# Two graph layers on one core: the second layer a slot later, and a new order of work on all engines

**Profiler page.** The page is one execution under the profiler, slowest core; times in us unless marked ns, Lnnn a source line. Parts: engine busy times, 40 slices in busy tenths (PEclk is TensorE's granted clock), DMA queues, the critical chain, the costliest instruction groups (busy, mean ns, idle before and its releaser), DMA issues.

```text
span 2348.9 us, 53256 instructions
## 1 busy us (share of the span) xinstructions
PE 2060.3 (88%) x16580; PEld 1316.6 (56%) x16580; DVE 1812.4 (77%) x4289; ACT 1601.3 (68%) x4370; POOL 1422.0 (61%) x1422
## 2 busy tenths in 40 slices
PE   4698989989999899898998998989989989899974
PEld 3455655555556555565565565655655556556541
DVE  4677788788787887877878878778788787887864
ACT  2466677676776776767777767677777676777763
POOL 0356666666666666665666666656666666566662
PEclk9799999999999999999999999999999999999996
DMA  4567666666666666667666666667666666666651
GB/s 144 129 146 149 154 155 156 150 160 152 154 161 155 144 160 156 152 153 162 150 156 153 159 148 161 153 152 160 155 145 158 157 152 154 160 153 153 146 113 45
DMA packets 676049, 350.77 MB, mean 149 GB/s; under 512 B 558256, under 2 KB 574640, under 8 KB 676016
## 3 DMA queue, kind: packets, MB, share of 16 engines
q1 hardware_dynamic: 676016, 350.36, 65.0%
HBM read 81.79 MB, written 33.55 MB: 49 GB/s over the span
## 4 chain that ended last, share of the span: by engine, by line
DVE 25%; issue 19%; POOL 17%; PE 17%; DMA 10%; ACT 8%; SPq 2%; DVEq 1%; POOLq 1%; ACTq 0%
DMA h2T<-h_parts 10%; POOL probs L453 4%; POOL p_parts L458 4%; ACT h L724 4%; PE ps_whh L497 3%; DVE h_parts L819 3%; POOL rstd L465 3%; PE ps_whh L498 3%; PE ps_whh L500 3%; PE ps_o L497 3%; PE ps_o L498 3%; PE ps_o L500 3%; DVE exp_h L981 2%; DVE wh_lo L821 2%; DVE x L957 2%
## 5 line engine op out<-in xcount | busy, mean ns | idle before, releaser
L425 POOL TENSOR_TENSOR qk_lo<-qk,qk_hi 128x512 f16<-128x512 f32 x256 | 306.5, 1216 | 347.6 <-DVE qk_hi L828 347.6
L690 ACT ACTIVATE probs<-probs,neg_max 128x128 f32<-128x128 f32 x1024 | 395.4, 396 | 3.1 <-DVE neg_max L903 3.1
L497 PE MATMUL ps_whh<-w1T_lo,h2T 128*128 128x512 f16 x512 | 199.6, 390 | 198.1 <-DMA h2T<-h_parts 198.1
L434 POOL TENSOR_TENSOR rstd<-var_eps,minus_half 128x1 f32<-128x1 f32 x128 | 70.5, 551 | 433.0 <-DVE var_eps L835 404.6
L458 POOL TENSOR_TENSOR p_parts<-probs,p_parts 128x512 f16<-128x512 f32 x256 | 292.4, 1163 | 1.7 <-ACT p_parts L710 1.7
L453 POOL TENSOR_TENSOR probs<-probs,row_inv_scaled 128x512 f32<-128x512 f32 x256 | 261.1, 1041 | 19.3 <-DVE row_inv_scaled L942 6.6
L710 ACT ACTIVATE p_parts<-probs 128x512 f16<-128x512 f32 x256 | 161.1, 630 | 152.3 <-POOL probs L453 152.3
L724 ACT ACTIVATE h<-x,shift,rstd 128x512 f32<-128x512 f32 x128 | 104.1, 813 | 233.6 <-DVE shift L840 233.6
L671 ACT ACTIVATE h<-x_norm,shift,rstd 128x512 f32<-128x512 f32 x128 | 104.2, 814 | 193.8 <-DVE shift L840 193.8
L864 DVE SCALAR_TENSOR_TENSOR leaky<-ps_v_edge,edge_relu 128x128 f32<-128x128 f32 x128 | 37.4, 292 | 234.0 <-ACT edge_relu L654 234.0
L840 DVE TENSOR_SCALAR shift<-mean_var,rstd 128x1 f32<-128x1 f32 x256 | 54.8, 214 | 192.9 <-POOL rstd L434 123.6
(11 more groups left out here) (159 smaller groups left out, 6576.4 us busy)
## 6 DMA issues: line engine op xcount, KB each, us to landing
x_norm<-in_x SPq DMA_DIRECT2D x128, 256.0 KB, 2.9
x_res<-in_x SPq DMA_DIRECT2D x128, 256.0 KB, 2.7
k_hi_hi<-qk_hi SPq DMA_DIRECT2D x256, 128.0 KB, 3.0
k_lo_lo<-qk_lo SPq DMA_DIRECT2D x256, 128.0 KB, 2.8
out<-y SPq DMA_DIRECT2D x128, 256.0 KB, 2.2
q_hi_lo<-qk_hi SPq DMA_DIRECT2D x128, 128.0 KB, 3.0
q_hi_lo<-qk_lo SPq DMA_DIRECT2D x128, 128.0 KB, 3.0
adj_sb<-in_adj SPq DMA_DIRECT2D x128, 64.0 KB, 1.8
```

The lines of the kernel that those rows point to most:

```text
L425: nc.gpsimd.tensor_tensor(qk_lo[:, t % 2, f0:f0 + 2], qk[:, f0:f0 + 2], qk_hi[:, t % 2, f0:f0 + 2], ALU.subtract).then_inc(done, 1)
L497: pe.matmul(dst, a_hi(c), b_lo(c), start=(c == 0), stop=False)
L690: ins = nc.scalar.activation(probs[:, u % 2, h], probs[:, u % 2, h], ACT.Exp, bias=neg_max[:, u % 2, h:h + 1], accum_out=row_sum[:, u % 2, ...
```

**Old kernel.**

| what | before |
|---|---|
| time, median of 3 runs (range) | 2348.52 us (2348.5 to 2348.58) |
| profiled execution: time / span | 2350.69 / 2348.9 us |
| busy: PE / DVE / ACT / POOL | 88% / 77% / 68% / 61% |
| mean granted TensorE clock | 0.981 |
| DMA: moved / busy share of 16 engines | 350.36 MB / 65.0% |
| transposes from issue to landing, median: h1T / pT / h2T | 3.5 / 4.4 / 3.1 us |
| DVE low part of h (128x512), mean of one | 0.678 us |
| DVE in one slot near 1200 us: x2 / statistics / barred / aggregate / var_eps | 0.75 / 0.69 / 0.22 / 0.17 / 0.15 us |

**Reference program.**

```python
# layer 0: attention of 8 heads of 64
h = relu(layernorm(x))
q, k, v = h @ Wq.T + bq, h @ Wk.T + bk, h @ Wv.T + bv
scores = (q @ k.T) * 64 ** -0.5 * (2 * adj)      # per head
ctx = softmax(scores, axis=-1) @ v
x = x + ctx @ Wo.T + bo
# layer 1: graph attention
h = relu(layernorm(x))
Wh = h @ W
e = leaky_relu(Wh @ a[:512] + (Wh @ a[512:]).T, 0.2)
att = softmax(where(adj > 0.5, e, -9e15), axis=1)
x = x + elu(att @ Wh)
```

**Change tried.**

- Layer two runs one slot later: the product with W and the edges are those of graph t-3 (t-2 before), the rest those of t-4 (t-3 before); there is one slot more at the end.
- Every engine gets a new order of work within a slot. The kernel is written as small functions that `slot` calls in order.
- The scores read qk_hi and qk_lo in place: per head three matmuls of 64 rows instead of two of 128, heads in the upper and the lower 64 rows taken in turn. The stacking copies by DMA are gone, and qk_hi and qk_lo have a second buffer.
- The host hands over the weights transposed and the biases as columns; the transposes of the weights on TensorE are gone, and the largest absolute value is spread by TensorE and VectorE, not by GpSimd.
- The high part of the second layer's attention (att_hi) is made by ScalarE, not VectorE.

```diff
-FIRST_SLOT, LOOP_SLOT = -4, 5
+FIRST_SLOT, LOOP_SLOT = -4, 6
...
-        qk_hi = sb("qk_hi", [P, 2, C, 2 * S], F16)
-        qk_lo = sb("qk_lo", [P, 2, C, 2 * S], F16)
-        q_hi_lo = sb("q_hi_lo", [P, 2, HC, C, 2 * S], F16)
-        k_hi_hi = sb("k_hi_hi", [P, 2, HC, C, 2 * S], F16)
-        k_lo_lo = sb("k_lo_lo", [P, 2, HC, C, 2 * S], F16)
+        qk_hi = sb("qk_hi", [P, 2, 2, C, 2 * S], F16)
+        qk_lo = sb("qk_lo", [P, 2, 2, C, 2 * S], F16)
...
         # SyncE
+            def turn_h1(t):
                 u = t + 4
                 if has(u):
                     s0 = (u % 2) * S
                     sp.dma_start_transpose(h1T[:, u // 2 % 2, :, :, s0:s0 + S].rearrange("p h c s -> p (h c) s"),
                                            h1_parts[:, u % 2].rearrange("p h e -> p (h e)"))\
                       .then_inc(h1_turned[u % 2], 16)
+            def slot(t):
+                probs_split(t)
+                load_x_norm(t)
+                turn_probs(t)
+                store_y(t)
+                h2_split(t)
+                load_adj(t)
+                turn_h2(t)
+                h1_split(t)
+                load_x_res(t)
+                turn_h1(t)
...
         # GpSimd
+            def slot(t):
+                rstd_1(t)
+                x_and_bias(t)
+                qk_low_b(t)
+                probs_over_sum(t)
+                att_low(t)
+                qk_low_a(t)
+                probs_low(t, 0)
+                rstd_2(t)
+                probs_low(t, 1)
+                result(t)
...
         # TensorE
+            def pair_turned(t):
+                if pair_ahead(t):
+                    pair = (t // 2 + 1) * 2
+                    for j in range(2):
+                        pe.wait_ge(h1_turned[j], n(16 * (pair // 2 + 1), 32))
...
+            def scores(t):
...
+                    for f in range(C):
+                        for step, (q_part, k_part) in enumerate(((qk_hi, qk_lo), (qk_lo, qk_hi), (qk_hi, qk_hi))):
+                            for r in range(HC):
+                                rows, at = slice(r * D, (r + 1) * D), place(f * HC + r) * S
+                                mm = pe.matmul(ps_s[:, at:at + S], q_part[rows, buf, 1, f, s0:s0 + S],
+                                               k_part[rows, buf, 0, f, s0:s0 + S], start=(step == 0),
+                                               stop=(step == 2))
...
+            def slot(t):
+                pair_turned(t)
+                project_qk(t, 2, qk_b_psum, qk_b_made)
+                scores(t)
+                wh_product(t)
+                project_qk(t, 0, qk_a_psum, qk_a_made)
+                context(t)
+                values(t)
+                o_product(t)
+                h_product(t)
+                edges(t)
...
         # ScalarE
+            def slot(t):
+                edges_relu(t)
+                evacuate_qk(t, 2, qk_b_psum, qk_b_lo_made, qk_b_made)
+                wh_high(t)
+                scores_exp(t)
+                context_high(t)
+                edges_exp(t)
+                evacuate_qk(t, 0, qk_a_psum, qk_a_lo_made, qk_a_made)
+                values_high(t)
+                att_high(t)
+                probs_high(t, 0)
+                norm_1(t)
+                probs_high(t, 1)
+                elu_parts(t)
+                norm_2(t)
...
         # VectorE
+            def h1_low(t):
                 u = t + 4
                 if has(u):
                     dve.wait_ge(h1_hi_made, n(u + 1))
                     split_low(h1_parts[:, u % 2, 1], h1[:], h1_parts[:, u % 2, 0], h1_lo_made)
...
+            def slot(t):
+                scores_mask(t)
+                norm_1_stats(t)
+                norm_1_stats_done(t)
+                times_a(t, 0)
+                variance(t + 4, 0, aggr1, var1)
+                edges_leaky(t)
+                h2_low(t)
+                shifted(t + 4, 0, rstd1, shift1, h1_made)
+                high_part(t, 2, qk_b_made, qk_b_hi_made)
+                row_inverse(t)
+                context_low(t)
+                att_inverse(t)
+                att_over_sum(t)
+                high_part(t, 0, qk_a_made, qk_a_hi_made)
+                values_low(t)
+                times_a(t, 1)
+                residual(t)
+                norm_2_stats_done(t)
+                barred_pairs(t)
+                variance(t - 1, 1, aggr2, var2)
+                h1_low(t)
+                wh_low(t)
+                shifted(t - 1, 1, rstd2, shift2, h2_made)
+                elu_and_x(t)
```

More of the change, by code:

```diff
@@ L268, in has, with largest_rows, place, pair_buf @@
             return 0 <= u < B
-        TURNED = {-3: (0,), -2: (1, 2), -1: (3,)}
+        SPREAD = {-4: (0,), -3: (1,), -2: (2,), -1: (3,), 1: (4,)}
         SPLIT = {-3: (0,), -2: (1, 2), 0: (3,), 1: (4,)}
[L275 to L288, removed]
+        W_PARTS = 2
+        W_COLS = C * E // W_PARTS
+        def largest_rows(j):
+            return ps_wh[:, 0:3 * P] if j == 0 else ps_wh[:, 0:P]
+        def place(h):
+            return (h % HC) * C + h // HC
+        def pair_buf(t):
+            return (t // 2 + 1) % 2
         HALVES = slice(0, H // 2), slice(H // 2, H)
@@ L308, in _ @@
             sp.dma_start(x_norm[:, 1], x[1]).then_inc(x_norm_in[1], 16)
-            with nc.allow_non_contiguous_dma(reason="two bias columns, once"):
-                sp.dma_start(bk_col[:], bk.rearrange("(c p) -> p c", p=P)).then_inc(bias_columns_in, 16)
-                sp.dma_start(bq_col[:], bq.rearrange("(c p) -> p c", p=P)).then_inc(bias_columns_in, 16)
+            sp.dma_start(b_col[:], bias_columns.rearrange("p (b c) -> p b c", b=3)).then_inc(bias_columns_in, 16)
             load_w(1)
@@ L326, in before, with probs_split @@
                     load_w(t + 6)
-            def slot(t):
+            def probs_split(t):
                 u = t - 1
@@ L335, in slot, with turn_probs, load_x_norm @@
                     sp.wait_ge(p_lo_made, n(2 * (u + 1), 2 * TURNS))
+            def turn_probs(t):
+                u = t - 1
+                if has(u):
+                    sp.dma_start_transpose(pT[:].rearrange("p l h s -> p (l h) s"),
+                                           p_parts[:].rearrange("p l h s -> p (l h s)")).then_inc(p_turned, 16)
+            def load_x_norm(t):
                 u = t + 7
@@ L340, in slot, with h2_split @@
                       .then_inc(x_norm_in[u % TURNS], 16)
[L341 to L344, removed]
+            def h2_split(t):
                 u = t - 2
@@ L350, in slot, with turn_h2, load_adj @@
                     sp.wait_ge(h2_lo_made, n(u + 1))
+            def turn_h2(t):
+                u = t - 2
+                if has(u):
+                    sp.dma_start_transpose(h2T[:, u % 2].rearrange("p h c s -> p (h c) s"),
+                                           h2_parts[:, u % 2].rearrange("p h e -> p (h e)"))\
+                      .then_inc(h2_turned[u % 2], 16)
+            def load_adj(t):
                 u = t + 2
@@ L355, in slot, with load_x_res, store_y @@
                       .then_inc(adj_in[u % TURNS], 16)
-                u = t - 2
+            def load_x_res(t):
+                u = t + 2
                 if has(u):
[L358 to L361, removed]
+                    at = u if n.turn is None else n.turn * TURNS + u
+                    sp.dma_start(x_res[:, u % TURNS], x[bass.ds(at, 1)].rearrange("a p d -> (a p) d"))\
+                      .then_inc(x_res_in[u % TURNS], 16)
+            def store_y(t):
+                u = t - 5
                 if has(u):
@@ L409, in _, with rstd_1 @@
             nc.gpsimd.tensor_scalar(bar[:], ident[:], BAR, None, ALU.mult).then_inc(ident_made, 1)
[L411 to L419, removed]
             def low_part(t, f0, hi_made, done):
                 pool.wait_ge(hi_made, n(t + 3))
[L423 to L428, removed]
+                at = (slice(None), pair_buf(t), t % 2, slice(f0, f0 + 2))
+                nc.gpsimd.tensor_tensor(qk_lo[at], qk[:, f0:f0 + 2], qk_hi[at], ALU.subtract).then_inc(done, 1)
+            def rstd_1(t):
                 u = t + 4
@@ L455, in slot, with att_low, probs_low, rstd_2 @@
                                                 .to_broadcast([P, H // 2, S]), ALU.mult).then_inc(probs_made, 1)
[L456 to L459, removed]
+            def att_low(t):
+                u = t - 4
+                if has(u):
+                    pool.wait_ge(att_hi_made, n(u + 1))
+                    nc.gpsimd.tensor_tensor(att_lo[:], att_norm[:], att_hi[:], ALU.subtract).then_inc(att_lo_made, 1)
+            def probs_low(t, j):
+                u, heads = t, HALVES[j]
+                if has(u):
+                    pool.wait_ge(p_hi_made, n(2 * u + j + 1, 2 * TURNS))
+                    nc.gpsimd.tensor_tensor(p_parts[:, 1, heads], probs[:, u % 2, heads], p_parts[:, 0, heads],
+                                            ALU.subtract).then_inc(p_lo_made, 1)
+            def rstd_2(t):
                 u = t - 1
```

(225 more changed lines are left out.)

306 lines of the change are left out of this document (99 added, 207 removed).

**Effect.** Run time went up by 15.0%.

The changed kernel takes 2700.36 us (median of 4 runs, 2699.63 to 2705.78) against 2348.55 us, a ratio of 1.150 (95% interval 1.148 to 1.152): 352 us slower. The direction was forecast, the size was not; the time lies 90 us above the range.

The account below looks back on a forecast made before the run. TensorE, held by a loop through h1T, was to take 18.55 us per slot against 17.49: 127 x 1.06 = 135 us more, less 15, gives 2470 us; with some slow clock, likeliest 2505 us, range 2400 to 2610 us.

Parts of the forecast that it names:

- The main cause: Even slot's first projection on TensorE: needs h1 split and transposed in the slot just before, 18.55 us per slot against 17.49.
- The latencies behind the output product: Odd slot's end: x2 0.13 us behind the product, 2.6 to the low part's end, 0.6 to issue, 3.5 for the transpose.
- The idle time: TensorE after the output product: 1.2 us of work left, then idle about 5.7 us on every second slot.
- The step that failed: the clock: TensorE behind the idle time: slow clock, if at most pairs 1 to 2 us more each, 60 to 130 us in part.
- the two slots: TensorE from even slot's start to end of odd slot's output product: about 15.7 + 14.5 = 30.2 us of work.
- the ring: Loop through h1T over TensorE, VectorE, SyncE and the transpose: about 37.1 us per pair of slots.
- a start: Start of the kernel: shorter, saving perhaps 15 us once.
- The gains: TensorE: the h2T wait, 198.1 us, goes; unstacked scores cost about 0.2 us less; the start saves perhaps 15 us.
- The strongest alternative put forward: h1T transpose in time after all: a slot costs 15.7 us of TensorE work, about 2110 us; chance of faster 0.14.

**Why the prediction was right in direction and wrong in size.**

**The main cause, as forecast.** TensorE starts every even slot with a projection that reads the h1T of a pair, and the second h1 of the pair is split and transposed in the slot just before. The new order puts VectorE's low part of h1 behind the residual, hence behind that slot's output product. TensorE then has 0.8 us of work left, while VectorE, SyncE and the transpose need 7.0 us. The changed kernel stands idle there 63 times, 390 us in all, with the clock at half behind it. Done one slot further ahead with the same order on every engine, the first norm is in time, and the kernel takes 2201.5 instead of 2700.4 us: this one lateness costs 499 us, more than the whole loss of 352 us. Put into the kernel before, with only the SyncE order that goes with it, the late low part makes that kernel 594 us slower (one run).

**The latencies behind the output product held, one of them by luck.** Forecast were 0.13 us to the residual x2, 2.6 us to the end of the low part, 0.6 us to the issue and 3.5 us for the transpose; measured 0.17, 2.61, 0.60 and 3.59 us. The 0.17 us has another reason than the one given: x2 did not wait for the product but for VectorE's own work before it. The idle time was forecast at 5.7 us and came out at 6.2 us, mainly because TensorE had 0.8 us of work left and not 1.2 us.

**The step that failed: the clock.** The prediction saw that an idle time of this length halves the clock, and priced it at 1 to 2 us "at most pairs", but then added only 35 us to its sum of 2470 us, about 0.55 us per pair, for a forecast of 2505 us. Measured: all 63 projections behind the wait began at half clock, and in the pair shown the projection took 4.93 instead of 2.6 us. With filler matmuls in the idle time, which keep the clock at 1.00 and leave the wait, the kernel takes 2564.7 us: the clock costs 136 us, 2.2 us per pair. So 100 us of the 195 us between forecast and result lie here. The rows gave the hint and were read too softly: after a 7.0 us wait near the start of the kernel before, the 4 busy us behind it were still at 0.50, and a loop with a wait of nearly that length repeats this on every turn. That agrees with the Trainium skill, TensorE: Matmul & The Clock Gate, section "HAM oscillation — how this bites in real kernels", which describes a loop whose wait throttles the clock again on each turn.

**A second term too small: the two slots, for VectorE was left out of them.** The prediction took 30.2 us of TensorE work from the even slot's start to the end of the odd slot's output product, and let VectorE into the ring only behind it. With the fillers, so without the clock's part, this stretch averages 31.8 us over the pairs between 400 and 2400 us of the trace, 1.6 us a pair or some 100 us in all more than forecast. About half of that is VectorE: it works from the even slot's scores to the low part almost without a gap, and TensorE waits for its ctxT_lo. With GpSimd's bias add moved out of its way the stretch falls from 34.0 to 33.2 us, x2 begins to wait for the product, and the kernel takes 2650.3 us, 50 us less. (Both times include the clock's part.) Of the other 0.8 us some 0.6 is a wait for the transposed probabilities; the rest was not followed up. The two terms, 100 us each, cover the 195 us, with a start that gained 11 us more than forecast on the other side.

**What lay behind it: VectorE slower than in the kernel before.** In the changed order the qk_hi cast takes 1280 ns (424 before), the scaling of row_inv 1079 (350) and the sum into exp_h 1411 (768); in the slots looked at each of them ran beside a GpSimd instruction. With the bias add moved away from the first cast of a slot, the casts average 816 ns. VectorE's idle time, almost 8 us per pair, comes after the odd slot's low part, where it cannot make up for this.

**The gains were real and hidden.** The wait for h2T (198 us) is gone. The scores' 24 half-height matmuls take about 0.7 us where 16 full ones took 0.9: pairs on the upper and the lower 64 rows start together, as the Trainium skill, TensorEngine Tiling (Array Packing), section "Key Properties", says that tiles operate independently. The first slot's row maximum comes at 58.9 us instead of 84.5 us, so the start saves 26 us, not 15. With the h1T wait removed these show as 2201.5 us, 6.3% below the kernel before. The strongest alternative put forward, a transpose in time and 2110 us, named the right condition but counted a slot as 15.7 us of TensorE work; with the transpose in time the slot takes 16.4 us, and VectorE is busy 97% of it. That last limit is read from the trace and was not tested alone.

**What to carry to other kernels.**

When work is moved within the slots of a software pipeline, write down for each transfer the slot and place where it is made and the one where it is first used, and add up the ring along every engine in it, also the one whose own work fills the time without a gap: an operation moved behind the slot's last product has a slack of what is left of the slot, and one slot more of distance (or an earlier place) is the remedy. Price an idle time of TensorE by the idle time and by the clock behind it, on every turn of the loop; if such a wait cannot be removed, matmuls with no use can pay (136 us here). Before two engines' orders are changed, look at which of their instructions will then meet, for durations measured in the old order may not hold.

**What the runs showed of the hardware.**

- After some 6.2 us without matmuls TensorE came back at 1.2 GHz in all 63 pairs of the changed kernel, and the projection behind took 4.93 us where it takes 2.6 us at 2.4 GHz. The waits of 1.6 us per slot in the kernel before left the clock at 1.00 (mean from 1000 to 1400 us). Matmuls whose results nobody reads kept it up as well as useful ones did.
- Some VectorE operations from SBUF to SBUF seem not to share with GpSimd but to stand behind its running instruction. In the changed kernel:

```profile
1205.13 0.68 DVE L895 TENSOR_TENSOR h_parts<-h,h_parts 128x512 f16<-128x512 f32 x1
1205.29 1.65 POOL L429 TENSOR_TENSOR x_res<-x_res,bo_all 128x512 f32<-128x512 f32 x1
...
1205.85 1.37 DVE L905 CAST qk_hi<-qk 128x512 f16<-128x512 f32 x1
```

  GpSimd's add starts while VectorE subtracts and takes 1.65 us, where it takes 1.27 us on average when it is moved to the end of its slot; VectorE's cast starts during the add and ends 0.28 us after the add's end (1206.94), whereas it averages 0.42 us in the kernel before. The durations read as if the later of the two waited each time. The Trainium skill, SBUF — State Buffer, section "SBUF: two separate sides", says this of the port pair that the two share, for VectorE instructions in a 2-port mode or with two inputs in SBUF: an exclusive lock, held for the whole instruction. The durations here agree.
- The added time is about as long for a small operation as for a large one: the scaling of 128x8 numbers went from 350 to 1079 ns, the cast of 128x512 from 424 to 1280 ns.
